# Two attention and mixture-of-experts layers: at most two indirect transfers of GpSimd under way

**Trace summary.** How to read it: one execution, slowest core, us unless ns; L and a number is a source line. 1 busy time by engine, 2 the same in 40 slices (tenths; PEclk the granted TensorE clock), 3 DMA queues, 4 the chain that set the end, 5 groups by cost and what they waited for, 6 DMA issues and landing times.

```text
span 417.7 us, 6768 instructions
## 1 busy us (share of the span) xinstructions
PE 320.0 (77%) x2074; PEld 234.8 (56%) x2074; DVE 246.8 (59%) x840; ACT 157.6 (38%) x376; POOL 150.2 (36%) x172
## 2 busy tenths in 40 slices
PE   1697999989887746679669999978674729889860
PEld 1455455654456735567544766544663719789760
DVE  2787868776585921466486678674762514446542
ACT  2534364545324511332224544443432214455440
POOL 3301213021711525210721032566184654636560
PEclk9998999999999976888899999998997757999995
DMA  7302672100656559753502330027584468989914
GB/s 242 142 1 64 180 211 71 34 0 2 202 164 177 166 158 274 196 152 101 138 6 53 75 77 6 25 83 230 147 255 133 131 163 238 289 259 359 354 31 151
DMA packets 48707, 59.92 MB, mean 143 GB/s; under 512 B 7677, under 2 KB 32003, under 8 KB 48672
## 3 DMA queue, kind: packets, MB, share of 16 engines
q1 hardware_dynamic: 41136, 51.19, 42.2%
q0 software_dynamic: 3520, 6.34, 4.6%
q10 hardware_dynamic: 4016, 1.97, 1.6%
HBM read 40.66 MB, written 12.37 MB: 127 GB/s over the span
## 4 chain that ended last, share of the span: by engine, by line
PE 24%; DVE 11%; issue 7%; DMA 4%; another core or an unknown queue 4%; POOL 2%; ACT 2%; SPq 1%; POOLq 0%; DVEq 0%
PE ps_s L1017 7%; PE ps_n L1009 2%; DVE negm L1202 2%; PE ps_d L1009 2%; DVE qr L1362 2%; POOL routed L607 2%; PE ps_t L878 2%; PE ps_s L925 2%; PE ps_a L905 2%; DVE hid L1364 2%; DMA routed<-pay,slot 2%; PE ps_a L906 1%; PE ps_s L926 1%; PE ps_n L942 1%
## 5 line engine op out<-in xcount | busy, mean ns | idle before, releaser
L1017 PE MATMUL ps_s<-xT,fw 128*128 128x128 f32 x488 | 76.5, 300 | 11.1 <-DVE xT L1372 6.2
L706 ACT ACTIVATE probs<-ps_s 103x512 f32<-103x512 f32 (+1 forms) x96 | 56.0, 596 | 63.5 <-PE ps_s L926 54.7
L1017 PEld LDWEIGHTS ps_s<-xT,fw 128*128 128x128 f32 x488 | 67.8, 211 | 14.5 <-DVE xT L1372 8.3
L607 POOL DMA_INDIRECT routed<-pay,slot x48 | 47.7, 993 | 60.7 <-DVE slot L1317 25.4
L1202 DVE TENSOR_REDUCE negm<-ps_a 128x4 f32<-128x308 f32 x128 | 53.9, 470 | 24.4 <-PE ps_a L906 19.0
L624 POOL DMA_INDIRECT expert_out<-xt x46 | 45.5, 989 | 35.2 <-ACT xt L771 23.2
L1362 DVE SCALAR_TENSOR_TENSOR qr<-qr,ps_s 128x256 f32<-128x256 f32 x46 | 19.3, 419 | 51.8 <-ACT qr L761 32.8
L925 PE MATMUL ps_s<-qs,ks 128*103 128x512 f32 (+1 forms) x96 | 45.7, 476 | 1.8 <-issue 1.1
L1009 PE MATMUL ps_n<-fw,hid 128*128 128x128 f32 x144 | 26.0, 308 | 19.0 <-DVE hid L1364 11.9
L906 PE MATMUL ps_a<-ks,qs 128*128 128x308 f32 x128 | 37.7, 328 | 2.3 <-DMA qs<-qhl 1.6
L926 PE MATMUL ps_s<-augT,aug 128*103 128x512 f32 (+1 forms) x96 | 39.0, 406 | 0.0
(11 more groups left out here) (180 smaller groups left out, 536.8 us busy)
## 6 DMA issues: line engine op xcount, KB each, us to landing
fw<-f_in SPq DMA_DIRECT2D x46, 384.0 KB
fw<-f_in SPq DMA_DIRECT2D x30, 321.0 KB
qs<-qhl SPq DMA_DIRECT2D x112, 64.0 KB, 2.0
xt<-routed SPq DMA_DIRECT2D x46, 65.0 KB
routed<-xt ACTq DMA_DIRECT2D x2, 960.0 KB, 4.9
xt<-routed SPq DMA_DIRECT2D x30, 64.0 KB
routed<-xt SPq DMA_DIRECT2D x30, 64.0 KB
routed<-pad SPq DMA_DIRECT2D x18, 65.0 KB
```

Source lines behind the costliest of these rows:

```text
L607: pool.indirect_dma_start(out=routed[part_of(n)], out_offset=bass.IndirectOffsetOnAxis(ap=slot[c][:, t:t + 1], axis=0), in_=(pay[c] if l e ...
L706: nc.scalar.activation(probs[0:KSIZE[j], s, :], ps_s[(NS * n + s) % SCORE_BANKS][0:KSIZE[j], :], ACT.Exp, scale=SCALE).then_inc(exp_ok, 1)
L1017: last = nc.tensor.matmul(up_bank[j % 2][:, c * P:(c + 1) * P], weights_of(j)[:, c * P:(c + 1) * P], xT[j % 2][:, :], start=True, stop=True)
```

**Timings so far.**

| what | value |
|---|---|
| time, median of 3 runs | 426.29 us (423.01 to 426.74) |
| profiled execution | 419.48 us, span 417.7 us |
| TensorE busy | 320.0 us (77%) |
| VectorE busy | 246.8 us (59%) |
| ScalarE busy | 157.6 us (38%) |
| GpSimd busy | 150.2 us (36%) |
| scatters (line 607) | 48, busy 47.7 us, 993 ns each |
| gathers (line 637) | 16, busy 15.3 us, 959 ns each |
| puts (line 624) | 46, busy 45.5 us, 989 ns each |
| GpSimd's transfer queue | 6.34 MB of 59.92 MB |

**Task.**

```python
x = x + tanh(g_xattn[0]) * L0_xattn(layernorm(x), ctx)
x = x + tanh(g_ffn[0])   * L0_ffn(layernorm(x))        # best expert of 8: relu(t W1 + b1) W2 + b2, times its probability
x = x + tanh(g_xattn[1]) * L1_xattn(layernorm(x), ctx, mask)
x = x + tanh(g_ffn[1])   * L1_ffn(layernorm(x))        # best two of 8: (silu(t Wg) * (t Wu)) Wd, weighted
```

**Modification.** Each indirect transfer first calls `room`, which waits for the landing of the transfer issued two before it, of whatever kind. Scatters and gathers then signal two semaphores in turn in place of one per batch, and who waited for a batch's scatters or gathers now waits for both counts. A put keeps the semaphore of its row buffer.

```diff
+IN_FLIGHT = 2
...
+            flying = []
+
+            def room(landed, value):
+
+                if len(flying) >= IN_FLIGHT:
+                    pool.wait_ge(*flying[-IN_FLIGHT])
+                flying.append((landed, value))
+
...
                 for c in range(CHOICES[l]):
                     t = b * TPB + i
+                    u = scatters(n) + i * CHOICES[l] + c
+                    room(scattered[u % IN_FLIGHT], 16 * (u // IN_FLIGHT + 1))
                     pool.indirect_dma_start(
                         out=routed[part_of(n)], out_offset=bass.IndirectOffsetOnAxis(ap=slot[c][:, t:t + 1], axis=0),
-                        in_=(pay[c] if l else pay_of(n))[:, (b % 2) * TPB + i, 0:ROW[l]], in_offset=None).then_inc(scattered[n], 16)
+                        in_=(pay[c] if l else pay_of(n))[:, (b % 2) * TPB + i, 0:ROW[l]], in_offset=None).then_inc(scattered[u % IN_FLIGHT], 16)
...
                 pool.wait_ge(f_y, j + 1)
+                room(*returned(j))
                 pool.indirect_dma_start(
                     out=expert_out, out_offset=bass.IndirectOffsetOnAxis(ap=rows_of(j)[:, D:D + 1].bitcast(I32), axis=0),
...
+                    room(gathered[t % IN_FLIGHT], 16 * (t // IN_FLIGHT + 1))
                     pool.indirect_dma_start(
                         out=yin[0][b][:, i * D:(i + 1) * D], out_offset=None,
-                        in_=routed[p], in_offset=bass.IndirectOffsetOnAxis(ap=slot[0][:, t:t + 1], axis=0)).then_inc(y_ld[0][b][0], 16)
+                        in_=routed[p], in_offset=bass.IndirectOffsetOnAxis(ap=slot[0][:, t:t + 1], axis=0)).then_inc(gathered[t % IN_FLIGHT], 16)
```

More of the change, by code:

```diff
@@ L355, in two_layers @@
         pay2_ok = sem("pay2_ok")
-        sh_ok, ex_ok, ohs_ok, slot_ok, scattered = sem("sh_ok"), sem("ex_ok"), sem("ohs_ok"), sem("slot_ok"), [sem(f"scattered{n}") for n in range(LAYERS * NB)]
+        sh_ok, ex_ok, ohs_ok, slot_ok, scattered = sem("sh_ok"), sem("ex_ok"), sem("ohs_ok"), sem("slot_ok"), [sem(f"scattered{i}") for i in range(IN_FLIGHT)]
         meta_ok = sem("meta_ok")
@@ L363, in two_layers @@
         f_put = [sem(f"f_put{i}") for i in range(ROWS)]
-        y_ld = [[[sem(f"y_ld{l}_{b}_{c}") for c in range(CHOICES[l])] for b in range(NB)] for l in range(LAYERS)]
+        y_ld = [[sem(f"y_ld{b}_{c}") for c in range(CHOICES[1])] for b in range(NB)]
+        gathered = [sem(f"gathered{i}") for i in range(IN_FLIGHT)]
         x_ok, o_put = sem("x_ok"), sem("o_put")
@@ L375, in pay_of, with scatters, turns @@
             return pay[0 if n >= NB else part_of(n)]
+        def scatters(n):
+            return TPB * sum(CHOICES[m // NB] for m in range(n))
+        def turns(count, i):
+            return len(range(i, count, IN_FLIGHT))
         def by_dma(n):
@@ L497, in load_rows @@
                 if t == 0:
-                    for n in range(PART_NB * p, PART_NB * (p + 1)):
-                        sp.wait_ge(scattered[n], 16 * TPB * CHOICES[p // 2])
+                    for i in range(IN_FLIGHT):
+                        sp.wait_ge(scattered[i], 16 * turns(scatters(PART_NB * (p + 1)), i))
                     if p // 2:
@@ L526, in load_results @@
                         sp.wait_ge(x_ok, b + 1)
-                    sp.dma_start(yin[c][b].rearrange("p (t c) -> p t c", c=D), src).then_inc(y_ld[1][b][c], 16)
+                    sp.dma_start(yin[c][b].rearrange("p (t c) -> p t c", c=D), src).then_inc(y_ld[b][c], 16)
             def store(b):
@@ L614, in second_copy @@
                 pool.wait_ge(nrm2_ok, n + 1)
-                pool.wait_ge(scattered[n - 2], 16 * TPB * CHOICES[(n - 2) // NB])
+                for i in range(IN_FLIGHT):
+                    pool.wait_ge(scattered[i], 16 * turns(scatters(n - 1), i))
                 nc.gpsimd.tensor_copy(pay[1][:, at, 0:D], pay[0][:, at, 0:D]).then_inc(pay2_ok, 1)
@@ L1243, in normalise2 @@
                     m = n - NB if n < NB + 2 else n - 2
-                    dve.wait_ge(scattered[m], 16 * TPB * CHOICES[m // NB])
+                    for i in range(IN_FLIGHT):
+                        dve.wait_ge(scattered[i], 16 * turns(scatters(m + 1), i))
                 normalise(xs(n), lambda i: pay_of(n)[:, (n % 2) * TPB + i, 0:D], mv2, rstd2, nrm2_ok)
@@ L1377, in add_results @@
                 if l == 0:
-                    dve.wait_ge(y_ld[0][b][0], 16 * TPB)
+                    for i in range(IN_FLIGHT):
+                        dve.wait_ge(gathered[i], 16 * turns((b + 1) * TPB, i))
                     for i in range(TPB):
@@ L1385, in add_results @@
                 for c in range(CHOICES[l]):
-                    dve.wait_ge(y_ld[l][b][c], 16)
+                    dve.wait_ge(y_ld[b][c], 16)
                     last = nc.vector.tensor_tensor(dst, dst, yin[c][b], ALU.add)
```

**After the run.** The kernel now needs 5.7% more time.

| | before | after |
|---|---|---|
| median time | 423.51 us (10 runs, 420.18 to 427.94) | 450.44 us (10 runs, 444.37 to 456.95) |
| span of the profiled execution | 417.7 us | 448.3 us |
| GpSimd busy | 150.2 us | 149.1 us |
| TensorE busy | 320.0 us | 329.9 us |

The change makes the kernel slower: the ratio of after to before is 1.0567, with a 95% interval of 1.0503 to 1.0631. (Ratios here leave out executions that were disturbed, so they are not exactly the quotients of the medians.)

What follows compares the result with a forecast made beforehand. Hand-overs were taken to set the end, with GpSimd's norm work queued behind its transfers. Gathers 5 us, mixed transfers 7 and closing scatters with last puts 4 made 16 us, of which 14 were taken: 440 us, range 427.5 to 455.

Steps and rivals of the forecast that it cites:

- The landing as the price: Every indirect transfer: two under way give one per half landing, 1.06 us quiet, 3.2 us loaded; up to 2 us cost each.
- The last puts at about 1 us: End of the kernel: the last puts may add 1 us, within some 4 us together with the parts' closing scatters.
- The closing scatters of the parts at about 1 us each: Last scatters of each part: may add 1 us each, some 4 us in all together with the last puts.
- Quiet stretches free: Where DMA engines are nearly free: one transfer per 1.06 us, under GpSimd's own 1.25 us, so the wait costs nothing.
- The gathers at 5 us: First eight gathers: 20 us in place of 10, so the norm's work on the path into layer 1 slips about 5 us.
- The 14 mixed transfers of the last part's first batch 7 us slower: Between 299 and 320 us: 14 transfers take 35 us, so the scatters beginning at 324.73 us start some 7 us late.
- Landings shortened by fewer weight loads in the way: Loaded stretches: a later start leaves fewer weight loads in the way, shortening landings, so 14 of 16 us were taken.

**Why the prediction was right in direction and too small in size.**

**The main cause.** The puts of layer 1 wait for each other's landings while the experts' weights are being loaded. With only the puts limited to two under way, the kernel took 1.0404 times as long as before (1.0325 to 1.0482), out of 1.0567 for the whole change; the 36 puts that follow the last scatters went from 63.2 to 78.6 us. With four under way the loss was gone (0.987), and with an eighth of the weight bytes loaded for most of the layer's tiles GpSimd's idle time before puts fell from 52.0 to 33.1 us, under the same limit of two; what the profile puts down to other puts' landings fell from 25.0 to 1.5 us.

**The size.** The prediction was 440 us, 14 us more than before; the medians differ by 27 us, 450.44 against 423.51. Its terms missed both ways: the 5 us for the first gathers did not come, and the 1 us for the last puts was 13.9 us. That the sum came as near as it did is in part luck.

**The landing as the price: right.** The prediction said that a transfer would be held to half a landing, free in quiet stretches and up to 2 us in loaded ones, with an estimate of 5 us for a loaded landing. On the chain of the kernel after, the landings of puts among weight loads took 3.57 to 6.22 us from 374 us on, and a quiet one, of a put with hardly any rows, 2.14 us.

**The last puts at about 1 us: the step that failed.** The prediction gave the closing scatters of the parts and the last puts 4 us together. It took the wait under load for a matter of two stretches, the first gathers and the time from 299 to 320 us. Yet the puts went on through the densest weight loads of the kernel, with a DMA share of 0.82 from 342.83 to 405.29 us before the change, at one per 1.8 us (63.2 us for 35 steps), and half of a 5 us landing is 2.5 us. Summing over 35 steps would have given some 25 us at most; 13.9 us were lost there in the profiled execution (77.0 against 63.2 us). Of these, 3.4 us had reached TensorE by its last matmuls, which started 20.2 us late where the eleventh put had started 16.7 us late. The other 10.5 us are puts that were left over: eight of the 36 started after the last matmul, in place of one, and the last put 11.8 us after the last matmuls' start (424.76 to 436.60 us) in place of 1.4. One way to TensorE is SyncE's queue, which waited 35.2 us for puts ahead of row loads, with weight loads behind them. How much of the loss goes that way stays open: with the row loads issued later these waits fell to 22.6 us, but TensorE then waited longer for the rows, and the ratio was 1.0513.

**The closing scatters of the parts at about 1 us each: too small.** The eight that close the third part took 10.9 us before and 15.4 us after; as 12.3 to 12.4 us were measured in three kernels that do not hold these scatters to two, 3 to 4.5 us of it come with the limit. The eight that close the last part went from 10.1 to 14.5 us.

**Quiet stretches free: nearly, not quite.** The puts left over after the last matmul run beside almost nothing (a DMA share of 0.07 from 425.44 to 437 us), and the prediction's half landing of 1.06 us says that they should go at GpSimd's own 1.25 us. They went at 1.47 us (nine steps from 423.40 to 436.60 us). On the chain a put that waits starts 0.71 us after the landing, which the prediction left out. Landing and restart together are 2.85 us for the last put; starts two puts apart were 2.85 to 3.01 us here.

**The gathers at 5 us: wrong.** The first eight gathers did slow down, from 8.8 to 13.9 us between the first and the last start, but the work behind them had slack: the norm of layer 1's third batch was 1.0 us late, and with only layer 0's scatters and gathers limited the ratio was 0.9978 (0.9930 to 1.0026).

**The 14 mixed transfers of the last part's first batch 7 us slower: about right.** The prediction had 14 scatters and puts, from 299 us on, take 35 us, so that the next scatters would start some 7 us late. (Its own 35 us, counted from 299.41 us, would have made this 9.7 us.) These scatters started 14.1 us late, at 338.78 in place of 324.73 us, but 7.2 us of that were there when the stretch began; the stretch itself went from 25.3 to 32.2 us, 6.9 us more. What the prediction did not say is that it takes both kinds: from the first to the last of the part's 16 scatters it took 34.5 us with only scatters and gathers limited, 35.1 us with only puts limited, 35.5 us before, and 46.7 us with one limit for both. One limit of two over 23 mixed transfers is tighter than two limits of two. At the end, limiting scatters and gathers costs 0.76% by itself (0.17 to 1.35%), and what the mixture adds to the sum of the two parts, 1.0567 against 1.048, is too small beside the intervals to be put down to one thing.

**Landings shortened by fewer weight loads in the way: not shown.** The prediction took 2 us off its sum for this. In the kernel after, the landings were still 4 to 6 us long at 400 us; the chain of the kernel before shows no landings there to compare with.

**What to carry to other kernels.**

A limit on transfers under way is a rate: its cost is the landing, with the restart, divided by the number allowed, against the spacing that the work needs, summed over every transfer of a loaded stretch and not only where a chain passes through today. Take the landing from the busiest stretch, since here it was up to three times that of a quiet put with hardly any rows, and allow enough to cover it; four were enough where two cost 5.7%. One limit shared by several kinds of transfer lets each stall the other, and a queue that serves loads in order passes the stall on to loads that had nothing to do with it.

**What the runs showed of the hardware that was not expected.**

The step between a landing and the start of the transfer that waited for it was not the same for all transfers. On the chain of the kernel after, a put started 0.71 us after the landing of a put, a scatter 0.27 us after that of a scatter. One scatter, the first of its batch, started 0.74 us after the landing of a put:

```profile
282.41 0.27 issue
282.67 5.63 DMA routed<-pay,slot
...
338.03 0.74 issue
338.78 0.96 POOL routed L627
...
387.50 0.71 issue
388.21 0.56 POOL expert_out L646
```

The put differs from the scatter in that it has a bounds check against a register, and the first scatter of a batch has other waits in front of it; whether either makes the difference was not tried.
